# Value products of two steps in one burst, with six probability buffers and three groups of operand buffers

## What was changed

At the end of each step the value products of the steps in `BURSTS` go out: step 0 alone, then 1 and 2 together, 3 and 4, 5 and 6, 7 and 8. Probabilities have six buffers in place of four, the operand stacks three in place of four, and the load of group 3 is issued in the loop.

```diff
-RING = 4
+RING = 3
...
-PROBS = 4
+PROBS = 6
 LAG = 2
-SUM_ROUND = 4
+
+BURSTS = {0: (0,), 2: (1, 2), 4: (3, 4), 6: (5, 6), 8: (7, 8)}
...
             load(0)
             load(1)
             load(2)
-            load(3)
             set_rows(0)
...
                         if step and unit and beside_second(*step):
                             two_beside(step, n, unit)
-                            if n == PER_STEP - 1 and SUM_ROUND < MAPS:
-                                pv(g, k)
-                            continue
-                        for j in range(PAIRS):
-                            if PAIRS * n + j == SUM_ROUND:
-                                pv(g, k)
-                            beside(step, PAIRS * n + j, unit)
-                    if SUM_ROUND == MAPS:
-                        pv(g, k)
+                        else:
+                            for j in range(PAIRS):
+                                beside(step, PAIRS * n + j, unit)
+                    for v in BURSTS.get(k, ()):
+                        pv(g, v)
```

## What the kernel has to compute

```python
xn = _layernorm(x)
# layer 0, for each of the two halves s of the differential pair
s1 = einsum('bhqd,bhkd->bhqk', q1, k1) * scale + causal
a1 = softmax(s1)                  # a2 likewise from q2, k2
attn = einsum('bhqk,bhkd->bhqd', a1 - lam_full * a2, v) * (1.0 - LAMBDA_INIT)
# layer 1
probs = softmax(where(causal, q @ k / sqrt(32), min))
out = einsum('bhqk,bhkd->bqhd', probs, v)
return x + attn @ wo.T + mlp(xn, modulated by out)
```

## Where the time went without the edit

| | before |
|---|---|
| time, median of 3 (range) | 2294.84 us (2294.1 to 2296.09) |
| profiled execution: its time, its span | 2303.25 us, 2301.2 us |
| TensorE busy, whole span | 2157.7 us (94%) |
| VectorE busy, whole span | 1426.5 us (62%) |
| ScalarE busy, whole span | 1020.3 us (44%) |
| 600 to 1000 us: PE, DVE, ACT busy | 386.12, 310.64, 271.32 us |
| 1000 to 1400 us: PE, DVE, ACT busy | 388.13, 302.29, 262.65 us |
| granted clock, 600 to 1400 us | 1.00 |

### Its profile

One profiled execution on the slowest core, in us unless ns is written; L12 is line 12 of the kernel. 1 busy time (PEld: TensorE's weight loads), 2 busy tenths in 40 slices (PEclk: granted clock), 3 DMA queues, 4 the chain that ended last, 5 costly groups with the idle time before them and its releaser, 6 DMA issues. The chain is left out here.

```text
span 2301.2 us, 40901 instructions
## 1 busy us (share of the span) xinstructions
PE 2157.7 (94%) x16776; PEld 1440.5 (63%) x16776; DVE 1426.5 (62%) x1861; ACT 1020.3 (44%) x1852; POOL 244.1 (11%) x217
## 2 busy tenths in 40 slices
PE   3999969999999999999999999999796999999999
PEld 3888856555555555555555555555375888888887
DVE  4777646777777777777777766666135444434443
ACT  3333312666666666666666655565511011111000
POOL 1544520000000000000000000000000111111111
PEclk9999985999999999999999999999898999999999
DMA  5455473332223333333223553530271000000001
GB/s 193 167 192 206 169 221 43 48 46 43 41 41 48 46 48 48 48 48 45 42 40 45 118 108 74 118 64 9 110 275 40 28 28 27 17 10 27 27 1 73
DMA packets 96876, 173.88 MB, mean 76 GB/s; under 512 B 31706, under 2 KB 44634, under 8 KB 95722
## 3 DMA queue, kind: packets, MB, share of 16 engines
q1 hardware_dynamic: 96708, 171.50, 30.5%
HBM read 108.47 MB, written 61.15 MB: 74 GB/s over the span
## 5 line engine op out<-in xcount | busy, mean ns | idle before, releaser
L1113 ACT ACTIVATE att_probs<-att_scores_t 128x512 f32<-128x512 f32 x1440 | 786.1, 601 | 471.6 <-PE att_scores_t L1022 351.0
L959 PE MATMUL att_scores<-att_k_stack,att_q_stack 48*128 48x512 f32 (+5 forms) x1920 | 708.3, 422 | 48.2 <-DVE att_neg_tops L1154 19.8
L1009 PE MATMUL att_scores_t<-att_q_stack,att_k_stack 50*128 50x512 f32 (+5 forms) x1920 | 722.3, 425 | 11.4 <-ACT att_probs L1113 10.5
L1151 DVE TENSOR_REDUCE att_neg_tops<-att_scores 128x2 f32<-128x1024 f32 x480 | 565.2, 1221 | 105.7 <-PE att_scores L959 60.0
L1009 PEld LDWEIGHTS att_scores_t<-att_q_stack,att_k_stack 50*128 50x128 f32 (+1 forms) x1920 | 351.1, 189 | 257.2 <-ACT att_probs L1113 174.6
L959 PEld LDWEIGHTS att_scores<-att_k_stack,att_q_stack 48*128 48x128 f32 (+1 forms) x1920 | 356.1, 193 | 105.2 <-DVE att_neg_tops L1151 40.8
L1154 DVE TENSOR_REDUCE att_neg_tops<-att_scores 128x8 f32<-128x1024 f32 x240 | 293.9, 1225 | 197.4 <-PE att_scores L972 191.6
L1060 PE MATMUL att_out<-att_probs,att_v_stack 128*32 128x512 f32 (+3 forms) x3840 | 387.3, 499 | 0.0
L1619 PE MATMUL ps_gate_up<-ht_all,win 128*128 128x512 f32 x1536 | 365.8, 391 | 15.9 <-DVE win L1695 15.9
L972 PE MATMUL att_scores<-att_masks 64*128 64x128 bf16 (+1 forms) x2304 | 354.3, 227 | 0.0
L1022 PE MATMUL att_scores_t<-att_masks 64*128 64x128 bf16 (+1 forms) x2304 | 348.4, 225 | 0.0
(11 more groups left out here) (128 smaller groups left out, 1605.1 us busy)
## 6 DMA issues: line engine op xcount, KB each, us to landing
q_parts<-q_parts SPq DMA_DIRECT2D x48, 512.0 KB, 2.7
att_q_stack<-q_parts SPq DMA_DIRECT2D x192, 128.0 KB
k_parts<-q_parts SPq DMA_DIRECT2D x24, 512.0 KB, 3.6
att_k_stack<-k_parts SPq DMA_DIRECT2D x192, 64.0 KB
att_q_stack<-q_parts SPq DMA_DIRECT2D x24, 512.0 KB
att_k_stack<-k_parts SPq DMA_DIRECT2D x24, 512.0 KB
h_parts<-ht SPq DMA_DIRECT2D x16, 512.0 KB, 4.3
ht_all<-h_parts SPq DMA_DIRECT2D x2, 4096.0 KB, 24.3
```

The lines of the kernel that those rows point to most:

```text
L959: mm = nc.tensor.matmul(ps_s[:, bank_s + j, to:to + width], q, k, start=True, stop=diagonal is None)
L1009: mm = nc.tensor.matmul(ps_t[:, n % BANKS, to:to + width], k, q, start=True, stop=diagonal is None)
L1113: nc.scalar.activation(probs[:, (NS * g + s) % PROBS, map_of(g, s, e)], ps_t[:, n % BANKS], ACT.Exp, scale=layer_of(g).scale).then_inc(exp ...
L1151: nc.vector.tensor_reduce(tops[:, par, maps, to], ps_s[:, bank:bank + 2], AX.X, ALU.max, negate=True).then_inc(freed, 1)
```

## A guess before measuring

The prediction took TensorE to bound the attention: 32 to 48 us gained from fewer switches, less about 20 us of waits, net 12 to 28 us gained, giving 2275 us, range 2250 to 2303.

## Timing with the edit

Run time went up by 3.4%.

The changed kernel takes 2375.56 us (median, 2371.6 to 2377.22) against 2294.93 us for the kernel before in the same comparison: a ratio of 1.0345, interval 1.0333 to 1.0358. It is 80.6 us slower, outside the predicted range and on the other side.

What follows compares the result with a forecast made beforehand.

Steps and rivals of the forecast that it cites:

- TensorE bounds the attention: Attention, 600 to 1000 us: TensorE is busy 386 of 400 us, against 311 for VectorE and 271 for ScalarE.
- fewer places of change between score and value products: Four of nine switches per group go, 160 in all, at 0.2 to 0.3 us each: 32 to 48 us gained.
- 0.1 us had been put down without a row: Inside one burst of value products, 1.00 us start to start: 0.1 us of switching cost assumed.
- The 0.1 us read at each edge: Score products just before and after a burst: about 0.1 us lost at each edge, read from one burst.
- waits come only where two unmasked steps meet: Steps 5 and 6, once a group: TensorE waits about 0.5 us x 40 = 20 us for VectorE and ScalarE.
- masked steps lose nothing: Steps with masks take TensorE some 3 us, so joining bursts there costs no wait.
- three groups of operand buffers and six of probabilities cost nothing: Operand loads keep some 25 us to land and need less; six probability buffers keep exponentials from waiting for the later burst.
- The way to a slower kernel: All four pairs per group: TensorE waits 0.35 us each, 56 us against 40 gained, about 2311 us; chance of slower 0.20.

## Review

### Why the prediction was wrong

The main cause: with the value products of two steps joined into one burst, two steps of scores follow each other; TensorE then has four units of scores to put into two slots, one unit to a slot, and VectorE, which reads a unit in 1.22 us, gives the first slot back only after the next fill, the third unit or a turn of outputs, is due. In a group at full clock TensorE waited for it in all four pairs of steps, by 0.35 to 0.53 us. It was shown by cutting VectorE's reductions to half of their columns in the first layer: joining the bursts then cost 18.7 us (2283.62 against 2264.91 us) and not 80.6 (2375.56 against 2294.97), and the length of a group at full clock was the same with and without it (29.58 and 29.60 us). Of the 1.95 us that the scores of a group had lost by joining, 0.53 were left. Cutting ScalarE's exponentials instead left the joined kernel at 2369.3 us. With both cut, the joined kernel took 2236.89 and the single one 2238.05 us.

- **That TensorE bounds the attention and the gain lies in fewer places of change between score and value products.** The places do cost something, but about half of what was said: 0.2 to 0.3 us each was forecast, and the bursts of a group took 8.43 us in place of 8.97, 0.14 us for each of the four places. All of it came out of the burst itself, for which 0.1 us had been put down without a row. The 0.1 us read at each edge, from the first and last pair of scores, did not come back: with VectorE's reductions and ScalarE's exponentials both cut to half, a group got only 0.13 us shorter by joining. The Trainium skill, "TensorEngine Tiling (Array Packing)", section "Key Properties", says that changing the tiling mode drains the engine. The trace agrees that there is a cost, 0.14 us a place; how much of it is the drain no run here separates.
- **That waits come only where two unmasked steps meet, 0.5 us a group, and masked steps lose nothing.** This is the step that failed. All four pairs lost: steps 5 and 6, the only pair the prediction named, least (0.21 us), the pairs with masked steps 0.41, 0.45 and 0.88 us, together 1.95 us a group. The prediction compared TensorE's time for one step (1.71 us, or some 3 us with masks) with the readers' rate for one step (2.4 us), a rate against a rate. What the rows show is an order: the third unit cannot start until the first has been read, and the first could not be read before the burst had ended and the unit was filled. In steps 7 and 8 the third unit was due at 908.16 us and started at 908.69, just after the reduction that had begun at 907.41. The reading of the masked steps was off as well: in the group at 806.70 us of the kernel before, two of the four that the change pairs took 1.93 and 1.98 us, not some 3 us and less than the readers' 2.4. In the single schedule the burst stood between the second and the third unit and hid that read.
- **What was left out: the clock.** The profile before had 1.00 through the attention, and the prediction took that as given. In 19 of 30 groups the changed kernel's clock fell from 2.4 to 1.2 GHz, each time in or right after two steps without a burst between them, in which TensorE waited for VectorE and ScalarE, and those groups took 33.3 to 33.9 in place of 31.8 us: 31 us, two fifths of the loss. Joined bursts with VectorE's reductions alone cut to half still had 9 falls, with ScalarE's exponentials alone cut 17, with both cut none. The Trainium skill, "TensorE: Matmul & The Clock Gate", section "A second HAM failure mode: psum-queue depth-cycling", tells of a kernel whose clock oscillates because TensorE idles briefly and often between groups of products that cycle through PSUM. The trace agrees that long idle is not needed: between the start of its group at 866.90 us and the fall at 871.54 us TensorE was never idle for more than 0.24 us. But brief idle alone does not tell the kernels apart: the kernel before was idle 1.05 us a group, up to 0.55 us at a time, and kept its clock.
- **That three groups of operand buffers and six of probabilities cost nothing** held: with them and single bursts the kernel took 2294.97 us, ratio 0.9994 to the kernel before.
- **The way to a slower kernel** was named, as a side case: readers starved in all four pairs, 0.35 us each, 2311 us. That was the mechanism; 0.49 us a pair was measured, 0.14 us was gained for each place against it where 0.25 had been put down, and the clock was not in it.

The parts together, from the traces: 30 groups x 1.44 us = 43 us at full clock, 31 us of falls, and 6.5 us in the second layer (36.11 to 37.04 us a group), less 5 us at the start, give 75 us; the profiled spans differ by 73 us (2374.3 and 2301.2), the medians by 80.6.

What stays open: how the 0.88 us of steps 3 and 4 divide between the turn of the outputs, which takes one of the two slots there, and the units; why the shorter bursts were nearly offset by longer scores when reductions and exponentials were both cut to half; and what brings on a fall of the clock in some groups and not in others. The order of fill, read and fill is read from the rows; it was not tried with a third slot, which would part it from the speed of the reader.

### What to carry to other kernels

Work that an engine does between two fills of a small buffer is not only overhead: it is the time in which the other engine empties that buffer. Before joining such stretches, count how many fills now come in a row, and follow the order of the first one that reuses a slot: filled, read, reused. If the slots are fewer than the fills, TensorE may wait at the first reuse. A faster reader took that cost away here; more slots were not tried. The clock of TensorE can fall on top.

### What the runs showed of the hardware

- The clock fell to half although TensorE was never idle for more than 0.24 us between the start of the group (866.90 us) and the fall (871.54 us), and was busy 565.19 of 600 us between 600 and 1200 us (579.03 before). Each of the 19 falls cost its group some 1.65 us. From 868.86 us on the products of steps 5 and 6 mostly came singly, in place of two at a time on the two halves of the rows, but that is not what the falls need: with joined bursts and the row-maxima alone cut to half they came in pairs to the end (824.05 and 824.54 us) and the clock fell at 824.80 us, and with row-maxima and exponentials both cut many came singly (742.93 to 743.91 us) and it did not fall. From the first score of step 5 to the burst it took 3.88 and 3.72 us in the two cases with a fall and 3.00 us in the one without.
- Busy time of TensorE rose by 40 us for the same products, and most of that is the clock: the 19 groups with a fall were each busy 1.65 us longer than the others (31.56 and 29.91 us), 31 us in all. At full clock a group was busy 0.56 us longer than before (29.91 and 29.35 us) and idle 0.88 us longer. That a pair no longer runs together is seen in the starts of its two products, transposed scores (L1009) and scores (L959): equal where it does (906.30 and 906.31) and 0.53 us apart where it doesn't (908.16 and 908.69).
- Falling out of step costs little by itself: with row-maxima and exponentials both cut to half, of the 1440 products of L1009 in the 30 groups 629 started within 0.03 us of one of L959 in the joined kernel and 1258 in the single one, and the joined groups were the shortest of all. Their scores took 0.43 us a group longer (18.63 and 18.20 us); whether that is the price of it is not shown.
